# Row sums of fp32 partial sums: a product with a column of ones in place of four transposes and a reduction

## The chip, the cores and the metric

The kernel runs on one core of one Trainium2 chip. The metric is the device time in microseconds (us) from start to end of one execution; the number given for a kernel is the median of its runs. One execution is recorded by the profiler, and the traces below are from it.

## The reference

The input `x` has 8 x 1024 tokens with 512 features. With `xn` its layer norm, the layer returns `x + attn(xn) + ffn(xn)`. The attention mixes the 16 heads of one token; the feed-forward part is what the change touches:

```python
def _ternary_linear(x, w):
    alpha = jnp.mean(jnp.abs(w))
    w_t = jnp.sign(w) * (jnp.abs(w) > 0.5 * alpha).astype(w.dtype)
    w_q = w + jax.lax.stop_gradient(w_t - w)
    d = x.shape[-1]
    rms = jnp.sqrt(jnp.sum(x * x, axis=-1, keepdims=True)) / jnp.sqrt(jnp.asarray(d, x.dtype))
    x_norm = x / (rms + EPS)
    return jnp.einsum('bsd,fd->bsf', x_norm, w_q)
h = jax.nn.gelu(_ternary_linear(x, w_up), approximate=False)
return _ternary_linear(h, w_down)
```

`w_up` is 2048 x 512 and `w_down` 512 x 2048. For the second call the sum over 2048 features of the squares of `h` is needed for each token; the kernel multiplies the output of the down projection by the inverse root of it at the end.

## The kernel before

The 8192 tokens are worked in 16 groups `s` of 512 tokens, each of four tiles of 128 tokens (`TILES = 4`). Each engine has its own program, with the order written out by hand and semaphores between them; the loop over the groups is the same on each.

TensorE's `group` runs, for the four tiles `n`, the projections of K, Q and V (`project`, L290, 12 matmuls of 128x512 each), the two small steps of the attention (`scores`, L320, and `weigh`, L331, 64 fp32 matmuls of 32x32 each, placed on four slices of 32 partitions in turn), and four of the 16 feature blocks of the up projection (`up`, L308, 8 matmuls each into the PSUM banks `ud[0]` and `ud[1]`). Then `down` (L347) takes the four tiles one after the other, 32 matmuls each, tile `i` into bank `ud[i % 2]`. During tile 0, whose bank is `ud[0]`, bank `ud[1]` is free, and three things are put between the parts of tile 0: `scores` of tile 3 behind `g == 1`, `turn_sums` behind `g == 5` and `weigh` of tile 3 behind `g == 7`.

ScalarE (ACT) takes Gelu out of PSUM (L782), copies it to f16 (L795) and squares it (L788). VectorE (DVE) adds two squared blocks (`h_squares`, L599), and GpSimd (POOL) adds the results up (`h_add`, L898) into `hacc`, 128 partitions of 512 fp32: partition p holds, for each of the 512 tokens, the sum of squares of 16 of the 2048 features. What is left is the sum over partitions. For it:

- `turn_sums` (PE, L352 to L358) waits for the last Gelu and the last `hacc`, turns the four 128x128 blocks of `hacc` with fp32 transposes into `ud[1]`, which then has tokens on partitions, and signals `ss_turned`.
- `sum_squares` (DVE, L616) waits for `ss_turned`, reduces each 128x128 block to one column of `h_sum` (128x4), and signals `ss_ready`. On DVE it stands behind `h_squares(s, 7)`, `ln_stats` and `ln_var` of the next group, and ahead of `ln_scale`.
- `h_pow` (POOL, L879) takes the root, behind `ln_pow` (L875) of the next group. `h_gains` (DVE, L624 to L628) makes the gain, and `final` (DVE, L634) applies it to each tile's down projection and adds the rest; SP then stores the tile.
- `down` of tile 1 waits for `ss_ready` (L342) before it writes to `ud[1]`, and tiles 2 and 3 wait for `final` of the tile two before.

In the same stretch DVE, ACT and POOL prepare the next group's input (`normalise` L524, `x_hi` L759, `x_lo` L883), and SP turns it with DMA transposes (L221) for the next group's projections. At the start POOL's `prepare` (L854) fills the constants; `consts_made` counts four of them, and PE and DVE wait for the count (L313, L324, L389, L412).

Of the kernel before, what the change touches and what calls it, by code (L numbers as in the profile page):

```python
# [23 lines left out]
ALU = mybir.AluOpType  # L24
ACT = mybir.ActivationFunctionType
AX = mybir.AxisListType
F32 = mybir.dt.float32
# [3 lines left out]
P = 128  # L31
# [27 lines left out]
def layer_kernel(nc, x, w_qkv, b_qkv, w_up, w_down, out):  # L59
# [5 lines left out]
    TILES = 4  # L65
# [11 lines left out]
    with ExitStack() as ctx:  # L77
        def sb(name, shape, dt):
            return ctx.enter_context(nc.sbuf_tensor(name, shape, dt))

        def psum(name, shape, dt):
            return ctx.enter_context(nc.psum_tensor(name, shape, dt))

        def sem(name):
            return ctx.enter_context(nc.semaphore(name))
# [8 lines left out]
        ident32 = sb("ident32", [P, P], F32)  # L94
        same_token = sb("same_token", [P, D], F32)
        parity = sb("parity", [P, 2], F32)
        half = sb("half", [P, 2 * TILES], F32)
        cst = sb("cst", [P, 24], F32)
        parts = sb("parts", [P, 16], F32)
        g_parts = sb("g_parts", [P, 16], F32)  # L100
# [13 lines left out]
        h_sum, h_root, h_gain = (hn[:, n, :] for n in range(3))  # L114
# [18 lines left out]
        hT, hf, hsq, hpart, hacc, xres = (work[n] for n in ("hT", "hf", "hsq", "hpart", "hacc", "xres"))  # L133
# [5 lines left out]
        ud = [psum(f"ud{n}", [P, GT], F32) for n in range(2)]  # L139
# [22 lines left out]
        consts_made = sem("consts_made")  # L162
# [31 lines left out]
        ss_turned, ss_ready, ss_root = sem("ss_turned"), sem("ss_ready"), sem("ss_root")  # L194
# [4 lines left out]
        def wait_if_any(engine, semaphore, value):  # L199

            if not isinstance(value, int) or value > 0:
                engine.wait_ge(semaphore, value)
# [46 lines left out]
        def _(pe):  # L249
# [60 lines left out]
                last.then_inc(up_done, 1)  # L310

            def scores(s, i):
                pe.wait_ge(consts_made, 4)  # L313
                pe.wait_ge(kT_ready, 4 * s + i + 1)
                pe.wait_ge(qT_ready, 4 * s + i + 1)
                wait_if_any(pe, af_ready, 4 * s + i)
                for n in range(OCT):
                    for q in range(4):
                        own = slice(D * q, D * (q + 1))
                        last = pe.matmul(sc[own, n], KT[own, i % 2, n], QT[own, i % 2, n], start=True, stop=True)  # L320
                last.then_inc(sc_done, 1)

            def weigh(s, i):
                pe.wait_ge(consts_made, 4)  # L324
                pe.wait_ge(af_ready, 4 * s + i + 1)
                pe.wait_ge(vT_ready, 4 * s + i + 1)
                wait_if_any(pe, o1_ready, 4 * s + i)
                for n in range(OCT):
                    for q in range(4):
                        own = slice(D * q, D * (q + 1))  # L330
                        last = pe.matmul(ov[own, n], af[own, i % 2, n], VT[own, i % 2, n], start=True, stop=True)  # L331
                last.then_inc(av_done, 1)
# [19 lines left out]
            def turn_sums(s):  # L352

                pe.wait_ge(gelu_done, 16 * s + 16)
                pe.wait_ge(hacc_ready, 7 * s + 7)
                for i in range(TILES):
                    last = pe.transpose(ud[1][:, i * P:(i + 1) * P], hacc[:, i * P:(i + 1) * P], ident32[:])  # L357
                last.then_inc(ss_turned, 1)  # L358

            def group(s, more, begun=False):  # L360

                for n in range(4):
                    if begun and n == 1:
                        pe.wait_ge(wt_out, 32)
                    if n or not begun:
                        project(s, n, 0, 1)
                    if n >= 1:
                        scores(s, n - 1)
                    if n or not begun:
                        up(s, 4 * n)  # L370
                        project(s, n, 1, 0)
                        up(s, 4 * n + 1)
                    if n >= 1:
                        weigh(s, n - 1)
                    project(s, n, 2, 2)
                    up(s, 4 * n + 2)
                    up(s, 4 * n + 3)

                for i in range(TILES):
                    for g in range(PAIRS):  # L380
                        down(s, i, g)
                        if i == 0 and g == 1:
                            scores(s, 3)
                        if i == 0 and g == 5:
                            turn_sums(s)
                        if i == 0 and g == 7:
                            weigh(s, 3)

            pe.wait_ge(consts_made, 4)  # L389
            for i in range(TILES):  # L390
                turn_x(i)
            pe.wait_ge(xT_ready, TILES)
# [16 lines left out]
        def _(dve):  # L409
            def own_token():  # L410

                dve.wait_ge(consts_made, 4)  # L412
                dve.tensor_reduce(parity[:], ident32[:].rearrange("p (a u) -> p u a", u=2), AX.X,
                                  ALU.add).then_inc(same_token_ready, 1)
                dve.wait_ge(same_token_ready, 1)
                dve.tensor_scalar(same_token[:].rearrange("p (a u) -> p a u", u=2),
                                  parity[:].unsqueeze(1).broadcast_to([P, D // 2, 2]), 1.0, None,
                                  ALU.mult).then_inc(same_token_ready, 1)
                dve.wait_ge(same_token_ready, 2)
# [195 lines left out]

            def sum_squares(s):  # L616
                dve.wait_ge(ss_turned, s + 1)
                dve.tensor_reduce(h_sum, ud[1][:].rearrange("p (i f) -> p i f", i=TILES), AX.X,
                                  ALU.add).then_inc(ss_ready, 1)

            def h_gains(s):
                dve.wait_ge(ss_root, s + 1)
# [230 lines left out]
        def _(pool):  # L853
            def prepare():  # L854
                pool.memset(ident32[:], 1.0).then_inc(consts_step, 1)
                pool.memset(ident[:], 1.0).then_inc(consts_step, 1)
                pool.memset(minus_ident[:], -1.0).then_inc(consts_step, 1)
                pool.memset(half[:], 0.5).then_inc(consts_made, 1)
                pool.wait_ge(consts_step, 3)
                pool.affine_select(out=ident32[:], in_=ident32[:], compare_op=ALU.is_equal, fill=0.0, base=0,  # L860
                                   pattern=[[-1, P]], channel_multiplier=1).then_inc(consts_made, 1)
                pool.affine_select(out=ident[:], in_=ident[:], compare_op=ALU.is_equal, fill=0.0, base=0,
                                   pattern=[[-1, P]], channel_multiplier=1).then_inc(consts_made, 1)
                pool.affine_select(out=minus_ident[:], in_=minus_ident[:], compare_op=ALU.is_equal, fill=0.0, base=0,
                                   pattern=[[-1, P]], channel_multiplier=1).then_inc(consts_made, 1)
# [88 lines left out]
```

## Time and profile before

| | |
|---|---|
| median of 3 runs | 1629.63 us (1628.27 to 1630.41) |
| the profiled execution | 1628.89 us |
| its span, first to last instruction | 1627.2 us |
| busy TensorE (matmul) / weight loads | 97% / 49% |
| busy VectorE / ScalarE / GpSimd | 65% / 44% / 21% |
| instructions | 53034 |
| granted TensorE clock, mean | 1.00 |

The span is about 1.7 us shorter than the execution; that part lies ahead of the first and behind the last instruction. PE stands for TensorE's matmuls and PEld for its weight loads, which overlap with them. A matmul's record is longer than its distance to the next one, because matmuls are pipelined and their ends are modelled; how long one holds up the next is read from the starts. In a group of lines the last figure is the engine's idle time just before these instructions, and what ended it.

### The profile page before, as it was taken

The numbers are of one execution on the slowest core, as the hardware profiler recorded it, in microseconds if no ns is written. First come the engines' busy times: TensorE is split into PE (matmuls) and PEld (weight loads), VectorE is DVE, ScalarE is ACT, GpSimd is POOL, SyncE is SP. The second block draws the span as 40 slices with busy tenths as digits, with TensorE's granted clock in tenths as the row PEclk, the third lists the DMA queues.
The fourth block names the chain that finished last, engine by engine and source line by source line (L and its number), as shares of the span: only waits on it lengthen the run. The fifth ranks groups of instructions, "written<-read, shape, count | busy, mean of one in ns | idle before, by whom it ended". The sixth has DMA issues, their size and how long they took to land.

```text
span 1627.2 us, 53034 instructions
## 1 busy us (share of the span) xinstructions
PE 1583.2 (97%) x23136; PEld 791.9 (49%) x23136; DVE 1050.9 (65%) x1738; ACT 721.7 (44%) x884; POOL 344.9 (21%) x286
## 2 busy tenths in 40 slices
PE   1999999999999999999999999999999999999999
PEld 0654554545445454554545445454554545545454
DVE  6875775757567475775757667475775757667473
ACT  4852634526254351634526254351634526354351
POOL 2022131221312122121221312122121221312120
PEclk9999999999999999999999999999999999999999
DMA  8002001020210202001020110202001020110200
GB/s 329 2 28 53 28 22 39 24 54 28 48 35 2 54 28 54 28 20 36 28 54 28 46 36 2 54 28 54 28 16 40 28 54 28 39 43 2 53 3 27
DMA packets 84657, 65.25 MB, mean 40 GB/s; under 512 B 64848, under 2 KB 64848, under 8 KB 83920
## 3 DMA queue, kind: packets, MB, share of 16 engines
q1 hardware_dynamic: 84432, 61.62, 13.0%
q8 instruction: 218, 3.57, 0.9%
q14 instruction: 7, 0.06, 0.0%
HBM read 29.10 MB, written 16.78 MB: 28 GB/s over the span
## 4 chain that ended last, share of the span: by engine, by line
PE 97%; issue 1%; DVE 1%; ACT 0%; DMA 0%; POOL 0%; DVEq 0%
PE proj L290 31%; PE ud L308 28%; PE ud L347 27%; PE sc L320 5%; PE ov L331 5%; PE ud L357 0%; PE tp L265 0%; DMA x_next<-in_L_attn_x_dram 0%; ACT wdT L750 0%; DVE xf L524 0%; DVE parts L424 0%; PE sc L265 0%; PE ov L265 0%; DVE stats L482 0%; POOL root L875 0%
## 5 line engine op out<-in xcount | busy, mean ns | idle before, releaser
L290 PE MATMUL proj<-wq,xT 128*128 128x512 f16 x2304 | 531.5, 380 | 19.8 <-issue 19.5
L308 PE MATMUL ud<-xT,wuT 128*128 128x512 f16 x2048 | 473.8, 379 | 0.8 <-ACT region L782 0.8
L347 PE MATMUL ud<-wdT,region 128*128 128x512 f16 x2048 | 452.8, 379 | 0.0
L290 PEld LDWEIGHTS proj<-wq,xT 128*128 128x128 f16 x2304 | 221.0, 98 | 286.0 <-issue 28.5
L898 POOL TENSOR_TENSOR region<-region 128x512 f32<-128x512 f32 x112 | 160.0, 1429 | 812.6 <-DVE region L599 812.6
L347 PEld LDWEIGHTS ud<-wdT,region 128*128 128x128 f16 x2048 | 197.8, 98 | 231.8
L308 PEld LDWEIGHTS ud<-xT,wuT 128*128 128x128 f16 x2048 | 196.3, 98 | 233.2 <-ACT region L782 1.3
L782 ACT ACTIVATE region<-ud 128x512 f32<-128x512 f32 x256 | 152.6, 597 | 340.6 <-PE ud L308 339.9
L592 DVE SCALAR_TENSOR_TENSOR region<-region 128x1024 f16<-128x1024 f32 x128 | 156.8, 1225 | 188.4 <-ACT region L795 188.3
L530 DVE SCALAR_TENSOR_TENSOR region<-proj,ln,bias 128x512 f32<-128x512 f32 x192 | 141.6, 738 | 89.9 <-PE proj L290 89.9
L634 DVE SCALAR_TENSOR_TENSOR region<-ud,hn,region 128x512 f32<-128x512 f32 x64 | 48.0, 751 | 224.7 <-PE ud L347 224.1
L800 ACT ACTIVATE region<-region 128x512 f32<-128x512 f32 x64 | 40.4, 632 | 257.9 <-DVE region L541 257.9
L759 ACT CAST xs<-xf 128x512 f16<-128x512 f32 x60 | 35.6, 617 | 241.7 <-DVE xf L524 163.2
L795 ACT ACTIVATE region<-region 128x1024 f16<-128x1024 f32 x128 | 135.3, 1057 | 4.9
L788 ACT ACTIVATE region<-region 128x1024 f32<-128x1024 f32 x128 | 133.3, 1041 | 0.0
L888 POOL TENSOR_TENSOR region<-region,kinv 128x512 f32<-128x512 f32 x64 | 67.1, 1048 | 247.1 <-DVE kinv L549 247.1
L883 POOL TENSOR_TENSOR xs<-xf,xs 128x512 f16<-128x512 f32 x64 | 73.3, 1156 | 118.0 <-ACT xs L759 111.9
L320 PEld LDWEIGHTS sc<-region 32*32 32x32 f32 x8192 | 76.5, 104 | 30.1 <-issue 29.4
L331 PEld LDWEIGHTS ov<-region 32*32 32x32 f32 x8192 | 75.2, 104 | 27.1 <-issue 27.1
L320 PE MATMUL sc<-region 32*32 32x32 f32 x8192 | 84.9, 193 | 1.7 <-issue 1.7
L599 DVE TENSOR_TENSOR region<-region 128x512 f32<-128x512 f32 x128 | 85.2, 666 | 0.0
L782 ACT ACT_TABLE_LOAD x64 | 82.1, 1283 | 1.1
(102 smaller groups left out, 1055.8 us busy)
## 6 DMA issues: line engine op xcount, KB each, us to landing
x_next<-in_L_attn_x_dram SPq DMA_DIRECT2D x16, 1024.0 KB, 6.0
out_dram<-region SPq DMA_DIRECT2D x64, 256.0 KB, 2.2
region<-in_L_ffn_w_up_dram SPq DMA_DIRECT2D x4, 1024.0 KB, 17.7
region<-in_L_ffn_w_down_dram SPq DMA_DIRECT2D x4, 1024.0 KB, 14.8
region<-in_L_attn_W_qkv_dram SPq DMA_DIRECT2D x4, 768.0 KB, 9.1
xT<-xs SPq DMA_TRANSPOSE x60, 3.3
bias<-in_L_attn_b_qkv_dram SPq DMA_DIRECT2D x1, 768.0 KB, 12.3
```

Of the source, the lines that this page charges most:

```text
L290: last = pe.matmul(proj[n % 2][:], xT[:, part, c, i * P:(i + 1) * P], wq16[:, wpart, c, col * C:(col + 1) * C], start=(k == 0), stop=(k == ...
L308: last = pe.matmul(ud[f % 2][:], wuT[:, c, f * P:(f + 1) * P], xT[:, part, c, :], start=(c == 0 and part == 0), stop=(c == CC - 1 and part ...
L320: last = pe.matmul(sc[own, n], KT[own, i % 2, n], QT[own, i % 2, n], start=True, stop=True)
L331: last = pe.matmul(ov[own, n], af[own, i % 2, n], VT[own, i % 2, n], start=True, stop=True)
L347: last = pe.matmul(ud[i % 2][:], hT[:, part, f, i * P:(i + 1) * P], wdT[:, f, :], start=(f == 0 and part == 0), stop=(f == FC - 1 and part ...
L530: dve.scalar_tensor_tensor(out=dst, in0=proj[n % 2][:], scalar=gain[:, i:i + 1], in1=bias[:, col], op0=ALU.mult, op1=ALU.add).then_inc(pro ...
L592: dve.scalar_tensor_tensor(out=dst[1], in0=hp, scalar=H_SCALE, in1=dst[0], op0=ALU.mult, op1=ALU.subtract).then_inc(hlo_ready, 1)
L599: dve.tensor_tensor(hpart[:, p % 2], hsq[:, 0], hsq[:, 1], ALU.add).then_inc(hpart_ready, 1)
L782: act.activation(hf[:, p % 2, (f % 2) * GT:(f % 2 + 1) * GT], ud[f % 2][:], ACT.Gelu, scale=1.0 / X_SCALE).then_inc(gelu_done, 1)
L788: act.activation(hsq.rearrange("p a b -> p (a b)"), hf[:, p % 2], ACT.Square).then_inc(hsq_ready, 1)
L795: act.activation(hT[:, 0, 2 * p:2 * p + 2].rearrange("p a b -> p (a b)"), hf[:, p % 2], ACT.Copy, scale=H_SCALE).then_inc(hhi_ready, 1)
L898: pool.tensor_tensor(hacc, hpart[:, 0] if p == 1 else hacc, hpart[:, p % 2], ALU.add).then_inc(hacc_ready, 1)
```

## The change

The transposes become plain fp32 matmuls: each 128x128 block of `hacc` is the stationary side, one column of ones, `one_col`, the moving side, and the product is one column of `ud[1]`: for each token the sum over the 128 partitions. `sum_squares` then copies these four columns into `h_sum` in place of reducing 128x512. `one_col` is filled by one more memset in `prepare`, and the count of `consts_made` becomes five.

```diff
+        one_col = sb("one_col", [P, 1], F32)
...
             def scores(s, i):
-                pe.wait_ge(consts_made, 4)
+                pe.wait_ge(consts_made, 5)
...
                 for i in range(TILES):
-                    last = pe.transpose(ud[1][:, i * P:(i + 1) * P], hacc[:, i * P:(i + 1) * P], ident32[:])
+                    last = pe.matmul(ud[1][:, i:i + 1], hacc[:, i * P:(i + 1) * P], one_col[:], start=True, stop=True)
                 last.then_inc(ss_turned, 1)
...
             def sum_squares(s):
                 dve.wait_ge(ss_turned, s + 1)
-                dve.tensor_reduce(h_sum, ud[1][:].rearrange("p (i f) -> p i f", i=TILES), AX.X,
-                                  ALU.add).then_inc(ss_ready, 1)
+                dve.tensor_scalar(h_sum, ud[1][:, 0:TILES], 1.0, None, ALU.mult).then_inc(ss_ready, 1)
...
                 pool.memset(half[:], 0.5).then_inc(consts_made, 1)
+                pool.memset(one_col[:], 1.0).then_inc(consts_made, 1)
                 pool.wait_ge(consts_step, 3)
```

The same raised count stands in `weigh`, ahead of the first `turn_x` and in `own_token`.

## Rows read from the trace of the kernel before

**Rows 1.** The page: span, and the chain that ended last by engine.

```profile
span 1627.2 us, 53034 instructions
...
PE 97%; issue 1%; DVE 1%; ACT 0%; DMA 0%; POOL 0%; DVEq 0%
```

**Rows 2.** Groups by line: busy us, mean ns, idle us before them and releaser.

```profile
L290 PE MATMUL proj<-wq,xT 128*128 128x512 f16 x2304 | 531.5, 380 | 19.8 <-issue 19.5
L308 PE MATMUL ud<-xT,wuT 128*128 128x512 f16 x2048 | 473.8, 379 | 0.8 <-ACT region L782 0.8
L347 PE MATMUL ud<-wdT,region 128*128 128x512 f16 x2048 | 452.8, 379 | 0.0
```

**Rows 3.** Groups by line, shapes apart: the fp32 matmuls and weight loads.

```profile
L331 PE MATMUL ov<-region 32*32 32x32 f32 x8192 | 82.4, 193 | 0.0
...
L331 PEld LDWEIGHTS ov<-region 32*32 32x32 f32 x8192 | 75.2, 104 | 27.1 <-issue 27.1
...
L357 PE MATMUL ud<-ident,region 128*128 128x128 f32 x64 | 9.6, 273 | 0.0
...
L357 PEld LDWEIGHTS ud<-ident,region 128*128 128x128 f32 x64 | 8.0, 141 | 3.1
```

**Rows 4.** Timeline, TensorE, last group: start us, us, engine, line.

```profile
1599.33 0.38 PE L347 MATMUL ud<-wdT,region 128*128 128x512 f16 x1
1599.55 0.27 PE L357 MATMUL ud<-ident,region 128*128 128x128 f32 x1
...
1599.88 0.10 PEld L347 LDWEIGHTS ud<-wdT,region 128*128 128x128 f16 x1
...
1599.98 0.38 PE L347 MATMUL ud<-wdT,region 128*128 128x512 f16 x1
```

**Rows 5.** Timeline, first group, around `turn_sums`.

```profile
132.08 0.60 PE L357 MATMUL ud<-ident,region 128*128 128x128 f32 x4
...
133.29 0.68 DVE L618 TENSOR_REDUCE hn<-ud 128x4 f32<-128x512 f32 x1
133.46 1.69 POOL L875 TENSOR_TENSOR root<-var,half 128x8 f32<-128x8 f32 x1 [2.66 <-DVE var L499]
...
134.34 1.29 PE L331 MATMUL ov<-region 32*32 32x32 f32 x128
135.13 1.01 POOL L879 TENSOR_TENSOR hn<-hn,half 128x4 f32<-128x4 f32 x1
```

**Rows 6.** Timeline, start of the run: first and last of 32 matmuls of L265.

```profile
46.24 0.22 PE L265 MATMUL tp<-ident,region 128*128 128x128 f16 x1
...
47.97 0.22 PE L265 MATMUL ov<-minus_ident,wdT 128*128 128x128 f16 x1
```

**Rows 7.** TensorE at `weigh`; the windows row ends with clock, DMA share, GB/s.

```profile
134.03 0.38 PE L347 MATMUL ud<-wdT,region 128*128 128x512 f16 x1
...
135.55 0.11 PEld L347 LDWEIGHTS ud<-wdT,region 128*128 128x128 f16 x2
...
134.34:135.55 1.21, 1.21 (x129) 1.17 (x128) 0.33 (x2) 0.00 (x0) 1.21 (x2) 1.00 0.00 0
```

**Rows 8.** Groups by line: the reduction and a 128x4 operation of DVE.

```profile
L618 DVE TENSOR_REDUCE hn<-ud 128x4 f32<-128x512 f32 x16 | 11.0, 685 | 2.8 <-PE ud L357 2.7
...
L517 DVE TENSOR_SCALAR ln<-ln,cst 128x4 f32<-128x4 f32 x16 | 3.6, 222 | 0.0
```

**Rows 9.** Timeline, the last `final` of the run.

```profile
1623.95 0.75 DVE L634 SCALAR_TENSOR_TENSOR region<-ud,hn,region 128x512 f32<-128x512 f32 x1 [6.16 <-PE ud L347]
```

**Rows 10.** Timeline, the change from the second to the third group.

```profile
246.07 2.66 SPq L221 DMA_TRANSPOSE xT<-xs  x2
...
254.01 2.76 PE L290 MATMUL proj<-wq,xT 128*128 128x512 f16 x12
```

**Rows 11.** Timeline, the first microseconds.

```profile
1.22 0.10 POOL L858 MEMSET half<- 128x8 f32 x1
...
6.54 2.47 DVE L482 BATCH_NORM_STATS2 stats<-x_next 128x6 f32<-128x512 f32 x4 [3.59 <-DMA x_next<-in_L_attn_x_dram]
```

More of the change, by code:

```diff
@@ L323, in weigh @@
             def weigh(s, i):
-                pe.wait_ge(consts_made, 4)
+                pe.wait_ge(consts_made, 5)
                 pe.wait_ge(af_ready, 4 * s + i + 1)
@@ L387, in group @@
                             weigh(s, 3)
-            pe.wait_ge(consts_made, 4)
+            pe.wait_ge(consts_made, 5)
             for i in range(TILES):
@@ L410, in own_token @@
             def own_token():
-                dve.wait_ge(consts_made, 4)
+                dve.wait_ge(consts_made, 5)
                 dve.tensor_reduce(parity[:], ident32[:].rearrange("p (a u) -> p u a", u=2), AX.X,
```

## The prediction

> **What bounds the kernel now.** I read the page first, from the busy shares to the chain that ended last. TensorE is busy 97% of a span of 1627.2 us, and the chain gives PE 97% too, nearly all of it the three dense lines L290, L308 and L347 [rows 1, 2]. Then I read the groups by line, for the idle time in front of each. The 6,400 dense matmuls had 19.8, 0.8 and 0.0 us of idle time before them, and the first figure lies in the one-time start [rows 2]. So TensorE is late everywhere and the other engines wait for it. From this follows the rule for the sum: time that the change adds to or takes from TensorE's stream counts in full, 16 times, once for each group of 512 tokens. Time on DVE, ACT, POOL or the queues counts only if it makes TensorE wait, which it nowhere does in the steady part.
>
> **What goes away on TensorE.** Line 357 has 64 fp32 matmuls (four transposes for each of 16 groups) and 64 weight loads [rows 3]. Their busy sum, 9.6 us, is no price, because matmuls overlap. The price is how far they push the next matmul back, and for this I read the starts in the last group. The last dense matmul of L347 starts at 1599.33, the first transpose at 1599.55 (a normal distance of 0.22), and the next dense matmul at 1599.98 [rows 4]. So four transposes take 0.43 us, or 108 ns each, and 16 groups 6.9 us.
>
> Which of the two, load or matmul, sets these 108 ns? The load behind the block, an f16 load for a dense matmul, starts at 1599.88, just when the fourth transpose starts by this pace (1599.55 + 3 x 0.108 = 1599.87), and its matmul follows 0.10 us later [rows 4]. So a load runs under the matmul ahead of it. Elsewhere f16 loads of the same 128x128 shape keep up with a pace of 56 ns: 32 matmuls of L265, the first at 46.24 and the last at 47.97 [rows 6]. The f16 load behind the block could have let its matmul go after 56 ns and didn't, so it was the fourth transpose matmul that took the 0.10 us, and of an fp32 load of 128 columns the trace only says that it fits into 108 ns.
>
> **What comes in its place on TensorE.** Each call is now a plain fp32 matmul with 128 columns of `hacc` as weights and one column of ones as the moving side. A plain fp32 matmul is two records, where the fp32 transpose is one: `weigh` calls 64 matmuls for each of 64 token tiles, 4096 in all, and its line 331 has 8192 [rows 3]. So there will be 8 loads of 128x128 and 8 matmuls of 128x1 per group. The matmul of one column should be short: dense matmuls follow at 0.22 us with 512 columns [rows 4] and at 56 ns with 128 [rows 6]. And in `weigh`, where four slices of 32 partitions take turns, one slice's fp32 pair of load and matmul (32 columns each) comes every (1.29 - 0.193)/127 x 4 = 0.035 us [rows 3, 5]. So the load decides.
>
> No row shows a dense fp32 load at its own pace. Nearest rows, for the time from one pair to the next:
> - From below: 35 ns, the pair with 32 columns. I take this as the floor.
> - Near: 56 ns, the f16 load of 128 columns [rows 6], which is a bound on that load and may be nearer its matmul's pace.
> - Scaled: the load's record is 104 ns at 32 columns and 141 ns at 128 [rows 3], so 96 more columns add 37 ns. Added to the floor of 35 that is 72 ns.
> - From above: 108 ns, the transpose's pace, if its load and its matmul happened to be equally long.
> - Far above: 141 ns, load records end to end, if a load can't run ahead under a matmul of one column.
>
> I take 64 ns, the middle of the near and the scaled value, because the records' lengths are the only rows that tell fp32 loads of two widths apart. The block then is seven such distances, and an eighth in which the f16 load of the next dense matmul has only a one-column matmul to hide under: 56 ns. That gives 7 x 64 + 56 = 504 ns against 430, +0.07 us per group and **+1.2 us** for 16. The ends: pace 35 gives 301 ns, -0.13 per group, -2.1 us; pace 72 gives 560 ns, +2.1 us; pace 108 gives 812 ns, +0.38 per group, +6.1 us; pace 141 gives 7 x 141 + 98 = 1085 ns, +10.5 us. The first new load costs nothing: it hides under the last dense matmul as the transpose's does now. If it didn't, the entry into `weigh` prices it: its matmul starts 0.31 us after the last dense one where 0.22 is normal, 0.09 too much [rows 5, 7], 1.4 us over 16 groups.
>
> The row of L357's load (141 ns against 104 for 32 columns) shows no pace by itself, only a difference of 37 ns for 96 columns, and that speaks for a fast load [rows 3]. A rule of the Trainium skill speaks against the change here: its page TensorE: Matmul & The Clock Gate, section LDWEIGHTS (loading the stationary operand), puts a load at its columns divided by 1.2 per ns, 107 ns for 128, and the section Weight-path perf modes of the same page leaves fp32 out of the fast weight load; by that the sum would be +6.0 us. No run here shows yet whether it holds.
>
> **On VectorE.** `sum_squares` now copies 128x4 from PSUM in place of the reduction of 128x512. The reduction took 685 ns, and the slowest 128x4 operation in SBUF takes 222 [rows 8]. So about 0.46 us less per group, 7.4 us over the run (between that and nothing, as reading four columns of PSUM isn't in the trace), all hidden. What takes it up: in groups with a successor POOL is still at `ln_pow` (133.46 to 135.15) when the sum is ready at 133.97, so `h_pow` starts at 135.13 either way [rows 5]. TensorE's own wait for the sum, ahead of tile 1's down projection, is met at 133.97 while it gets there at 135.55 [rows 5, 7]; without that cover the 0.46 us would be a gain. Since the sum also starts later if the matmuls take longer, DVE's side matters too: it reaches the sum at 133.29 and the transposes end at 132.08 + 0.60 = 132.68, so there is 0.6 us of cover against a delay of at most 0.66, and 1.6 us more before TensorE asks for it [rows 5, 7]. In the last group `final` of tile 0 can come 0.5 us earlier, but the end is set by tile 3: `final` at 1623.95, released by TensorE after 6.16 us of idle DVE [rows 9]. Nothing there moves the end. Nor does the next group's start: the last turned tiles of one such group are issued at 246.07 to 248.73, and the first projection starts only at 254.01 [rows 10].
>
> **At the start.** One more memset on POOL, 0.10 us by its neighbour's row, ahead of the masks that DVE's `own_token` waits for. Behind that DVE is idle for 3.59 us until `x_next` lands [rows 11]. Price zero; without this cover 0.10 us. The raised count on `consts_made` adds no wait later on. Nothing is moved past another queue.
>
> **Sum.** The profiled execution took 1628.89 us, its span 1627.2; with +1.2 it is 1630.1. The median of the runs is 0.74 above that execution, so I give 1629.63 + 1.2 = 1630.8.
>
> **The rivals.**
> - **The load takes as long as the transpose's whole period** (slower): per group 0.38 us more, +6.1, 1635.7. It decides from a pace of about 83 ns on, where the loss passes 3.3 us. For it: twice as many full fp32 loads, with nothing long to hide under. Against it: the two records' lengths, and that nothing in the trace needs so slow a load. The rule of the Trainium skill named above would have it so.
> - **Load and matmul don't overlap** (slower): +10.5 to +11.9 us, 1640.1 to 1641.5. For it: after the last matmul of `weigh` (134.34 + 1.29 - 0.19 = 135.44) the next load starts only at 135.55 [rows 5, 7], so a load doesn't always run ahead. Against it: fp32 transpose loads do [rows 4], and the exception changes from 32x32 to 128x128.
> - **Load as short as the 32-column one**: pace 35, -2.1 us, 1627.5; still inside what counts as no change. A gain over 3.3 us needs a pace under 24 ns, below every row.
> - **The change does nothing that can be seen**, because the shorter reduction is hidden and the block stays as long: the likeliest case itself, told apart from it only by the starts.
> - **The clock falls** because the array is thinly used (slower): the granted clock is 1.00 through `weigh`, which is just as thin for 1.2 us [rows 7]. Little for it.
>
> **Chances.** Likeliest (paces 50 to 83 ns): 0.55. Short load: 0.06, and beyond its row 0.03. Transpose's period: 0.27. No overlap: 0.07. Clock: 0.02. About 0.2%, 3.3 us, is what a measurement of this kernel can tell from no change. Faster: 0.03. Within: 0.55 + 0.06 = 0.61. Slower: 0.27 + 0.07 + 0.02 = 0.36. The range runs from the short load, 1627.4, to the pace of 108 with the entry exposed, 1629.6 + 6.1 + 1.4 = 1637.1; it leaves out 0.12. The likeliest case alone is 1629 to 1633.
>
> **What would show it.** In the trace after: line 357 with 128 matmuls and 128 loads (128x1 and 128x128); in the last group the distance from its first matmul to the next dense one, 0.50 us (0.81 for the second case, 1.09 for the third, 0.30 for the short load); L618 at about 0.2 us; L879 not earlier except in the last group; the idle time before L308 and L347 still near zero; granted clock 1.00. I am wrong if that distance isn't 0.45 to 0.63, or if TensorE waits for something at L347.

## The result, and the profile after

The changed kernel takes 1633.88 us (median of 12 runs, 1631.43 to 1635.6), the kernel before 1629.34 us (12 runs): 4.5 us more, a ratio of 1.0029 with a 95% interval of 1.0021 to 1.0037. It is slower by a little more than the 0.2% that the prediction set as the bound. The profiled execution took 1634.23 us.

The page, span and the chain that ended last by engine, against [rows 1]:

```profile
span 1632.5 us, 53163 instructions
...
PE 97%; issue 1%; DVE 1%; ACT 0%; DMA 0%; POOL 0%; DVEq 0%
```

The groups by line of the changed kernel (busy us, mean ns, idle before and its releaser), which answer to [rows 2, 3, 8]. All line numbers are one higher:

```profile
L291 PE MATMUL proj<-wq,xT 128*128 128x512 f16 x2304 | 531.7, 381 | 20.4 <-issue 20.2
L309 PE MATMUL ud<-xT,wuT 128*128 128x512 f16 x2048 | 473.9, 379 | 0.8 <-ACT region L782 0.8
L348 PE MATMUL ud<-wdT,region 128*128 128x512 f16 x2048 | 452.8, 379 | 0.0
...
L358 PEld LDWEIGHTS ud<-one_col,region 128*128 128x128 f32 x128 | 16.8, 192 | 2.3
...
L358 PE MATMUL ud<-one_col,region 128*128 128x1 f32 x128 | 15.2, 240 | 0.0
...
L619 DVE TENSOR_SCALAR hn<-ud 128x4 f32<-128x4 f32 x16 | 2.5, 158 | 3.9 <-PE ud L358 3.6
```

The dense lines are what they were. Two records per call have come as foreseen, 128 of them. The load's record is 192 ns long, where the transpose's was 141, for the same 128x128 fp32 block. And VectorE's instruction has gone from 685 to 158 ns.

The timeline of the last group (start us, us, engine, line), which answers to [rows 4]:

```profile
1604.29 0.38 PE L348 MATMUL ud<-wdT,region 128*128 128x512 f16 x1
1604.50 0.28 PE L358 MATMUL ud<-one_col,region 128*128 128x1 f32 x2
...
1604.50 0.95 PE L358 MATMUL ud<-one_col,region 128*128 128x1 f32 x8
...
1605.20 0.18 PEld L348 LDWEIGHTS ud<-wdT,region 128*128 128x128 f16 x1
...
1605.31 0.38 PE L348 MATMUL ud<-wdT,region 128*128 128x512 f16 x1
```

From the first fp32 matmul to the next dense one it is 1605.31 - 1604.50 = 0.81 us, against 0.43 to 0.44 before. The first two matmuls start 28 ns apart (the first record is 0.17 us long, and two together reach 0.28), six more follow at 112 ns, and the dense matmul 0.11 us after the last: 0.03 + 6 x 0.112 + 0.11 = 0.81. All 16 groups have the same distances within 1 ns. So TensorE's block costs 16 x (0.810 - 0.437) = 6.0 us more. That is somewhat more than the medians differ by; what can be said of the rest follows below.

### The profile page after: what moved, and what is told of

Its sections match the earlier page's. It is cut to its first block, busy times and chain, and to the rows that moved or that the text cites. A ratio compares the mean times of both kernels' runs of the same rounds, so it can differ in the third digit from the quotient of the medians.

```text
span 1632.5 us, 53163 instructions
## 1 busy us (share of the span) xinstructions
PE 1588.5 (97%) x23200; PEld 798.6 (49%) x23200; DVE 1043.0 (64%) x1738; ACT 721.6 (44%) x884; POOL 344.5 (21%) x287
## 4 chain that ended last, share of the span: by engine, by line
PE 97%; issue 1%; DVE 1%; ACT 0%; DMA 0%; POOL 0%; DVEq 0%
PE proj L291 31%; PE ud L309 27%; PE ud L348 27%; PE sc L321 5%; PE ov L332 5%; PE ud L358 1%; PE tp L266 0%; DMA x_next<-in_L_attn_x_dram 0%; ACT wdT L750 0%; DVE xf L525 0%; DVE parts L425 0%; PE ov L266 0%; PE sc L266 0%; DVE stats L483 0%; POOL root L876 0%
## 5 line engine op out<-in xcount | busy, mean ns | idle before, releaser
L291 PE MATMUL proj<-wq,xT 128*128 128x512 f16 x2304 | 531.7, 381 | 20.4 <-issue 20.2
L309 PE MATMUL ud<-xT,wuT 128*128 128x512 f16 x2048 | 473.9, 379 | 0.8 <-ACT region L782 0.8
L348 PE MATMUL ud<-wdT,region 128*128 128x512 f16 x2048 | 452.8, 379 | 0.0
L348 PEld LDWEIGHTS ud<-wdT,region 128*128 128x128 f16 x2048 | 197.9, 98 | 231.7
```

Source lines behind the costliest of these rows:

```text
L291: last = pe.matmul(proj[n % 2][:], xT[:, part, c, i * P:(i + 1) * P], wq16[:, wpart, c, col * C:(col + 1) * C], start=(k == 0), stop=(k == ...
L309: last = pe.matmul(ud[f % 2][:], wuT[:, c, f * P:(f + 1) * P], xT[:, part, c, :], start=(c == 0 and part == 0), stop=(c == CC - 1 and part ...
L348: last = pe.matmul(ud[i % 2][:], hT[:, part, f, i * P:(i + 1) * P], wdT[:, f, :], start=(f == 0 and part == 0), stop=(f == FC - 1 and part ...
```

## The experiments

Each ran beside the kernel before on the same chip, and its ratio is against that kernel there, whose median was 1632.2 us for E1 to E4, 1629.7 for E5 to E7, 1630.8 for E8 to E11 and 1631.2 for E12. E1 to E12 are names only; they stand here in the order of the argument. "Issue" as a releaser means that the engine waited for nothing that the views of the profile name. The distance from one start to the next is called the pace.

**Is VectorE's saving worth anything? (E1, E2)** Two kernels, each with one half of the change. In E1 the matmuls are new and VectorE's instruction is as long as before:

```diff
-                dve.tensor_scalar(h_sum, ud[1][:, 0:TILES], 1.0, None, ALU.mult).then_inc(ss_ready, 1)
+                dve.tensor_reduce(h_sum, ud[1][:, 0:TILES].unsqueeze(2).broadcast_to([P, TILES, P]), AX.X,
+                                  ALU.add).then_inc(ss_ready, 1)
```

> TensorE has the eight new matmuls, VectorE keeps an instruction as long as the old reduction (it reduces 128x512 elements, each of the four columns read 128 times; the root's factor takes that back). Theory A (only TensorE's block counts, 0.81 us against 0.44 in each of 16 groups): the same time as the changed kernel, 4 to 6 us above the kernel before, L619 near 0.68 us, the block still 0.81 us. Theory B (the trace's blocks say +6.0 us but the medians +4.7, and the missing 1.3 us are given back by VectorE's shorter instruction): 1.3 us more than the changed kernel, so about 6 us above the kernel before.

Measured: 1634.92 us, 1.0019 (1.0010 to 1.0028), 3.1 us above the kernel before by the ratio (2.8 by the medians, less than the 4 to 6 expected, with an interval of 1.6 to 4.6), the block 0.81 us, VectorE's instruction 690 ns. It isn't above the changed kernel's 1.0029, so theory B falls. E2 is the other half, the transposes with the short copy:

```diff
-                dve.tensor_reduce(h_sum, ud[1][:].rearrange("p (i f) -> p i f", i=TILES), AX.X,
-                                  ALU.add).then_inc(ss_ready, 1)
+                dve.tensor_scalar(h_sum, ud[1][:, 0:TILES], 1.0, None, ALU.mult).then_inc(ss_ready, 1)
```

> The transposes stay, VectorE copies four columns in place of the long reduction. It leaves out the sum over the 128 partitions (one column of each turned block stands for it), so it is for the time alone. Theory A (VectorE's saving is hidden): within 1 us of the kernel before. Theory B (the shorter instruction gives 1.3 us back): 1.3 us faster than the kernel before, 0.9992.

Measured: 1631.31 us, 1.0002 (0.9993 to 1.0011). The shorter instruction gives nothing that can be measured: theory B's 0.9992 lies just outside. So what the change costs is on TensorE.

**Load or matmul? (E4)** A longer moving side leaves the load as it is:

```diff
-        one_col = sb("one_col", [P, 1], F32)
+        one_col = sb("one_col", [P, D], F32)
...
-                    last = pe.matmul(ud[1][:, i:i + 1], hacc[:, i * P:(i + 1) * P], one_col[:], start=True, stop=True)
+                    last = pe.matmul(ud[1][:, i * D:(i + 1) * D], hacc[:, i * P:(i + 1) * P], one_col[:], start=True, stop=True)
```

> The moving side has 32 columns of ones in place of one, so the matmul is longer and the load is unchanged. Theory A (the load sets the pace): pace 112 ns as in the changed kernel, block 0.81 to 0.84 us, the same time as the changed kernel. Rival D (the pace is the load and the matmul one after the other, or the matmul alone): 64 more passes of a column, some 27 ns, on each of 8 pairs, 0.2 us a block, 3.5 us above the changed kernel.

Measured: 1637.26 us, 1.0031 (1.0020 to 1.0042). Its timeline, last group:

```profile
1608.42 0.97 PE L358 MATMUL ud<-one_col,region 128*128 128x32 f32 x8
1609.23 0.38 PE L348 MATMUL ud<-wdT,region 128*128 128x512 f16 x1
```

The block is 1609.23 - 1608.42 = 0.81 us, as with one column. A matmul 32 times as wide costs nothing, so the columns that the matmul streams don't set the pace. (That each plain fp32 pair has a fixed time of 112 ns, whatever its load, is still possible here; it is rival C of E6 and E3.)

**A cheaper load (E5).** The last addition on GpSimd writes f16, and the ones are f16:

```diff
-        one_col = sb("one_col", [P, 1], F32)
+        one_col = sb("one_col", [P, 1], F16)
+        hacc16 = sb("hacc16", [P, GT], F16)
...
-                    last = pe.matmul(ud[1][:, i:i + 1], hacc[:, i * P:(i + 1) * P], one_col[:], start=True, stop=True)
+                    last = pe.matmul(ud[1][:, i:i + 1], hacc16[:, i * P:(i + 1) * P], one_col[:], start=True, stop=True)
...
-                pool.tensor_tensor(hacc, hpart[:, 0] if p == 1 else hacc, hpart[:, p % 2],
+                pool.tensor_tensor(hacc16[:] if p == 7 else hacc, hpart[:, 0] if p == 1 else hacc, hpart[:, p % 2],
```

> The last addition on GpSimd writes the partial sums as f16 (the squares are scaled by 1/256 to fit, and the root's factor takes it back), and the column of ones is f16, so each of the four calls is one record with an f16 load. Theory A (the load sets the pace, and an f16 load of 128 columns takes 56 ns or less): four pairs and the next dense load take 28 + 2 x 56 + 56 = 0.20 to 0.28 us a block against 0.44 in the kernel before, 2.5 to 4 us faster than it. If an f16 load without a long matmul above it takes 112 ns as the fp32 one does: 28 + 2 x 112 + 112 = 0.36 us, 1 us faster.

Measured: 1624.47 us, 0.9970 (0.9958 to 0.9982), 5.2 us faster than the kernel before and the fastest version by time. Its timeline, last group:

```profile
1595.09 0.24 PE L359 MATMUL ud<-one_col,hacc 128*128 128x1 f16 x4
1595.19 1.67 PE L349 MATMUL ud<-wdT,region 128*128 128x512 f16 x7
```

The block is 0.10 us: four pairs of a full f16 load and a one-column matmul at 24 to 30 ns, half of what was expected. I had allowed 56 ns for such a load, because [rows 6] had no shorter distance; with a one-column matmul the pace of the same load is 25 ns, so there it wasn't the load that set it. The block saves 16 x (0.437 - 0.104) = 5.3 us, and 5.2 were measured. Two things change at once here, the type of the load and the number of pairs (4 in place of 8); the pace of one pair is what tells of the load, and 25 ns is a bound on it.

This is also where the rule weighed in the prediction can be compared. The pairs with an fp32 load of 128 columns follow at 112 ns in this case and those with an f16 load at 25. The Trainium skill (TensorE: Matmul & The Clock Gate, section LDWEIGHTS (loading the stationary operand)) would have 107 for both: the trace agrees for fp32, nearly, and not for f16. The Trainium skill (the same page, section Weight-path perf modes — Fast Weight Load (FWL) and DoubleRow) gives full-width loads other than fp32 a fast path, about two times as measured there; here it is a factor of 4.5.

One distance doesn't fit "each load has its price". An f16 load that stands behind a plain fp32 matmul isn't at 25 ns: in the changed kernel, in E4 and in E6 the dense matmul comes 0.11 us after the last fp32 one, in E3 0.10. Why the first f16 load behind fp32 is slow no run shows.

**Cover for the loads (E6).** Each call stands behind a dense matmul of its own:

```diff
-                        if i == 0 and g == 5:
-                            turn_sums(s)
...
+                        if turns and part == 0:
+                            turn_sums(s, f - 12)
```

> The four calls are not in one block but each behind another dense matmul of tile 0's down projection (first half of feature blocks 12 to 15), so that a 216 ns matmul covers the first of its two loads. Theory A (what the change costs is loads that nothing covers): each call costs 28 + 112 = 140 ns, four 0.56 us against 0.81 in one block, 4 us less than the changed kernel, about 2 us above the kernel before. Rival C (a fixed 112 ns for each fp32 record): 0.9 us a group, as the changed kernel or 1 us above it.

Measured: 1632.14 us, 1.0014 (1.0005 to 1.0023), 2.5 us above the kernel before. Its timeline, last group, the first of the four calls:

```profile
1602.13 0.28 PE L362 MATMUL ud<-one_col,region 128*128 128x1 f32 x2
1602.27 0.59 PE L349 MATMUL ud<-wdT,region 128*128 128x512 f16 x2
```

0.14 us from a call's first matmul to the dense one behind it, 0.56 for four, as expected. Both fp32 loads of a call are then hidden but for 28 ns, and what is left is the 0.11 us before the dense matmul, as behind the block. Rival C, which wanted 0.9 us, is out.

**Quarter loads (E3).** 16 calls of 32 columns each, each into its own 32 partitions:

```diff
-                for i in range(TILES):
-                    last = pe.matmul(ud[1][:, i:i + 1], hacc[:, i * P:(i + 1) * P], one_col[:], start=True, stop=True)
+                for n in range(GT // D):
+                    own = slice(D * (n % 4), D * (n % 4 + 1))
+                    last = pe.matmul(ud[1][own, n // 4:n // 4 + 1], hacc[:, n * D:(n + 1) * D], one_col[:],
+                                     start=True, stop=True)
```

> The same sums from 16 matmuls per group, each with 32 of the 128 columns of a block as weights and its own 32 partitions of the output: 32 records of load and matmul, the same number of weight columns in all. Theory A (the 112 ns from one pair to the next are the load's, 0.87 ns per column): 28 ns a pair or less, so the block is at most 0.9 us and as short as 0.3 us if loads of different columns overlap, plus 0.1 to 0.2 us for the change of tile shape; the time is between 1 us below and 9 us above the kernel before. Rival C (112 ns are a fixed time of a plain fp32 matmul, whatever its weights): 32 x 112 = 3.6 us a block, 50 us above the kernel before.

Measured: 1626.46 us, 0.9967 (0.9955 to 0.9979), 5.7 us faster, and that is more than theory A allows. Its timelines, last group and around 420 us:

```profile
1596.97 0.43 PE L359 MATMUL ud<-one_col,region 128*32 128x1 f32 x32
1597.33 1.04 PE L348 MATMUL ud<-wdT,region 128*128 128x512 f16 x4
...
420.63 1.29 PE L321 MATMUL sc<-region 32*32 32x32 f32 x128
```

The block is 0.36 us: the 32 pairs start 6 to 12 ns apart, one distance of 32 ns aside, and the dense matmul 0.10 us after the last. So the loads for different columns overlap, and a fixed 112 ns for each plain fp32 pair is excluded. But the entry to the block costs 0.31 us where 0.22 is normal (the 16 entries come to 4.95 us in the trace), so it saves nothing against the transposes: 0.36 + 0.31 against 0.44 + 0.22. The gain is elsewhere. In the kernel before the same stretch of `scores` looks like this:

```profile
420.33 1.10 PE L320 MATMUL sc<-region 32*32 32x32 f32 x106
421.94 0.38 PE L320 MATMUL sc<-region 32*32 32x32 f32 x22 [0.50 <-issue]
```

TensorE stops for a while after the 106th of the 128 records of tile 3, and nothing that the timeline names releases it. All 14 passes of the loop in the kernel before have this gap, always at the 106th record, 4.1 us in total. In the changed kernel it stands at the 102nd, in 11 passes, 3.0 us. With quarter loads it is gone. The group of `scores` sums it up for each kernel, busy us and idle us: 82.3 + 0.0 is a run without gaps. On the chip of E3 the transposes' program (E2) has 85.0 + 3.5 there, 6.2 us more, which covers the 5.7 us.

```profile
L321 PE MATMUL sc<-region 32*32 32x32 f32 x8192 | 82.3, 193 | 0.0
```

That is the quarter loads. The changed kernel:

```profile
L321 PE MATMUL sc<-region 32*32 32x32 f32 x8192 | 84.4, 193 | 1.3 <-issue 1.3
```

The kernel before:

```profile
L320 PE MATMUL sc<-region 32*32 32x32 f32 x8192 | 84.9, 193 | 1.7 <-issue 1.7
```

The changed kernel has four pairs more ahead of this place in TensorE's program, and its gap is four records earlier: a fixed place of the program, then. Theory F says that TensorE waits there for the next piece of its program.

The page's DMA queue q8, called "instruction", lets one look at this. It moves packets of 16,384 bytes. Ahead of the gap shown above the kernel before has one that starts between 419.4 and 419.5 us (packets, MB, share of 16 engines in this window):

```profile
q8 instruction: 1, 0.02, 66.2%
```

66.2% of 16 engines for 0.1 us is 1.06 us, so the packet lands at about 420.5, and TensorE goes on at 421.94, 1.4 us later. It is so everywhere: the ten traces with gaps in `scores` of tile 3 have 108 of them, and in all 108 a packet landed 1.2 to 1.6 us before TensorE went on. In the quarter loads the 79th record, which stands at the same place of the program, comes 6.7 to 7.0 us after the landing in the 14 passes of the loop, and there is no gap. So these gaps end with a fetch of instructions: where it comes early they are absent, where it comes late TensorE waits. What fills the 1.2 to 1.6 us behind the landing, and what starts a packet early or late, the trace doesn't tell.

**A shift alone (E8, E9, E10).** Small matmuls, put into TensorE's idle first microseconds, move the whole program and touch nothing in the groups. E8 is the kernel before with 28 of them:

```diff
             pe.wait_ge(consts_made, 4)
+            for n in range(28):
+                pe.matmul(ud[1][:, 0:1], ident[:], ident[:, 0:1], start=True, stop=True)
```

> The kernel before, with 28 matmuls of 128x1 put ahead of everything on TensorE, in its idle first microseconds; nothing in the groups is changed, but each later instruction of TensorE stands 56 places further on in its program. Found in the traces: the 14 groups of the loop have one gap each in scores of tile 3, of 0.15 to 0.7 us, always at the 106th of its 128 records in the kernel before and always at the 102nd in the changed kernel, whose program is 4 pairs longer ahead of it; in the kernel with quarter loads (28 pairs longer) it is gone, and that one was 5.4 us faster although its block took no less time than the transposes. Theory F (TensorE waits there for the next piece of its program, at a fixed place of it): the gap is gone, 4 us faster than the kernel before, 0.9975. Rival G (quarter loads themselves are worth 5 us): no change, 1.000.

Measured: 1688.38 us, 1.0352 (1.0337 to 1.0366). The gap is gone (`scores` at 82.3 + 0.0, as above), and I didn't foresee what came instead. Its group of the projections:

```profile
L290 PE MATMUL proj<-wq,xT 128*128 128x512 f16 x2304 | 550.8, 390 | 62.8 <-issue 62.8
```

The timeline at the head of one pass, and two stretches of it with the granted clock:

```profile
256.96 4.24 PE L290 MATMUL proj<-wq,xT 128*128 128x512 f16 x12 [3.55 <-issue]
```

```profile
256.90:260.00 3.10, 3.04 (x8) 1.13 (x9) 0.00 (x0) 0.00 (x0) 0.00 (x0) 0.50 0.02 5
260.00:263.00 3.00, 3.00 (x16) 1.35 (x15) 1.70 (x3) 0.00 (x0) 0.00 (x0) 1.00 0.00 0
```

At the head of 13 passes of the loop TensorE stands still for 3.1 to 3.7 us, again released by nothing that the timeline names: 62.8 - 19.8 = 43.0 us more idle time than in [rows 2]. After each stop the granted clock is 0.50 for a few us, the lower of the two levels (1.2 GHz), and 550.8 - 531.5 = 19.3 us of busy time come on top. Here too a packet belongs to it, one that starts between 253.8 and 253.9 us:

```profile
q8 instruction: 1, 0.02, 83.2%
```

TensorE stopped at 253.41, the packet started 0.4 us later and took 1.33 us, and the first projection came at 256.96, 1.8 us after the landing (1.5 to 1.8 us in the 13 passes). So the piece of program behind the jump back is asked for only when TensorE already stands, and this costs 15 times what the gap in `scores` did. Both waits, at the head and in `scores`, are waits for instructions. Theory F had the gap right and the total wrong (4 us faster expected, 57.6 slower measured), because it knew of only one place.

E9, the changed kernel shifted by 24, with the gap gone too:

> The changed kernel with 24 such matmuls ahead, so that scores of tile 3 stands where it does in the shifted kernel before. Theory F: the gap is gone here too, and the two differ by the block alone, 16 x (0.81 - 0.437) = 6.0 us; so 1 to 2 us above the kernel before, and 6.0 us above the shifted kernel before. Rival B2 (something else gives part of the block back): only 4 to 5 us above the shifted kernel before.

Measured: 1695.55 us, 1.0393 (1.0379 to 1.0407), 7.2 us above the shifted kernel before. With the gap absent in both, the two differ by no less than the block. That speaks against rival B2, which wanted 4 to 5 us, though with some 2.3 us of uncertainty on each of the two times it doesn't exclude it. What is above 6.0 us lies in other rows, as both have the stop at the loop's head: the projections with their idle time have 554.0 + 60.9 us against 550.8 + 62.8, and the up projection 474.8 against 473.9. E10 is the f16 sums with 28:

> The f16 sums with 28 such matmuls ahead. Theory F: its block (0.10 us against 0.44) and the vanished gap add up, -5.3 - 4 = -9 us, 0.9943 of the kernel before. Rival G: -5 us, as without the shift.

Measured: 1684.31 us, 1.0332 (1.0318 to 1.0346), with the same stop, where 9 us less than the kernel before were expected. Against the shifted kernel before it is 4.1 us faster, where the block alone gives 5.3.

**The gap brought back (E11).** The quarter loads are moved on by 100 further pairs:

> The quarter loads with 100 such matmuls ahead, 128 pairs further on than the kernel before, which is a whole piece of the program if a piece is 256 instructions. Theory F: the gap is back at the 106th record and the gain of 5.4 us is gone, the time within 2 us of the kernel before. Rival G: still about 5 us faster.

Measured: 1633.34 us, 1.0017 (1.0008 to 1.0026), 2.5 us above the kernel before, a little more than the 2 us allowed. So the gain of 5.7 us is gone, though the loops are the same. Its group of `scores`, and one of 14 gaps:

```profile
L321 PE MATMUL sc<-region 32*32 32x32 f32 x8192 | 84.8, 193 | 2.2 <-issue 2.2
```

```profile
226.95 0.38 PE L321 MATMUL sc<-region 32*32 32x32 f32 x22 [0.24 <-issue]
```

The gap is back, with 22 records behind it, so at the 106th, in all 14 passes. 128 pairs are 256 instructions, and a packet of 16,384 bytes holds so many if one takes 64 bytes, a size that I infer from the return and that no row states. The count of packets over the whole run (packets, MB, share), in the changed kernel:

```profile
q8 instruction: 218, 3.57, 0.9%
```

With quarter loads, without and with the 100 pairs ahead:

```profile
q8 instruction: 206, 3.38, 0.9%
```

```profile
q8 instruction: 219, 3.59, 0.9%
```

From one pass to the next the quarter loads take 13 packets, the kernel before 14, though the kernel before has the shorter program: where the loop lies in its pieces decides how many a pass has to fetch. The number of packets alone doesn't tell whether there is a gap in `scores`: E8, E9 and E10 have none there and take 218 too, but they have the stop at the head.

The two profiled executions, 1632.57 and 1626.35 us, differ by 6.2 us. The gaps in `scores` account for 87.0 - 82.3 = 4.7 of these and two new gaps of 0.6 us in `weigh` for 1.2.

**A small shift (E12).** The f16 sums once more:

> The f16 sums with 12 small matmuls ahead in place of 28. With 28 the gap in scores was gone in 13 of 13 passes of the loop, as theory F has it, but a new wait of about 3.7 us stood at the head of each pass. Theory F with both waits at fixed places of the program: with 12 the gap stands at the 94th record and is smaller than at the 106th (the mean was 0.29 us there, 0.27 at the 102nd, nothing at the 78th), and the head of the pass waits less than with 28; if not at all, the time is 5 to 8 us below the kernel before, 0.996. If the head's wait sets in with any shift, it is above the kernel before, by up to 50 us.

Measured: 1628.75 us, 0.9984 (0.9975 to 0.9993). Its groups of the projections and of `scores`, and the timeline of one gap:

```profile
L292 PE MATMUL proj<-wq,xT 128*128 128x512 f16 x2304 | 530.6, 380 | 25.0 <-issue 25.0
...
L322 PE MATMUL sc<-region 32*32 32x32 f32 x8192 | 83.4, 193 | 0.8 <-issue 0.8
```

```profile
909.75 0.44 PE L322 MATMUL sc<-region 32*32 32x32 f32 x30 [0.29 <-issue]
```

The gap stands at the 94th record, as expected, in 5 passes only, and `scores` is at 84.2 us in total. The loop's head already waits: 25.0 us of idle time before the projections against 20.7 without the shift. The timeline has such a wait at the head of 12 passes, of 0.2 to 0.8 us. At 2.4 us below the kernel before it is worse than the f16 sums as they were, and it meets neither of the two expected times: the head's wait has set in, but small.

**The block three times over (E7).**

```diff
-                for i in range(TILES):
+                for i in [n for r in range(3) for n in range(TILES)]:
```

> The block of four calls stands three times in a row, with the same result. Theory A (every ns of the block counts in full): 16 more pairs at 112 ns, 1.79 us a group, 28.7 us above the changed kernel, 33 to 35 us above the kernel before. Theory E (part of a longer block is given back later, as the 1.3 us between trace and medians hint, a quarter): 21 to 23 us above the changed kernel.

Measured: 1694.71 us, 1.0396 (1.0381 to 1.0412), 65.0 us above the kernel before where 33 to 35 were expected.

Its timeline, in the last group and at the head of a pass:

```profile
1664.17 2.73 PE L358 MATMUL ud<-one_col,region 128*128 128x1 f32 x24
1666.77 1.55 PE L348 MATMUL ud<-wdT,region 128*128 128x512 f16 x6
...
263.02 1.24 PE L291 MATMUL proj<-wq,xT 128*128 128x512 f16 x5 [1.46 <-issue]
```

And a stretch behind the first block (length, busy us of PE, PEld, DVE, ACT, POOL, then granted clock, DMA share, GB/s):

```profile
135.00:138.40 3.40, 3.40 (x35) 1.23 (x38) 1.87 (x12) 0.00 (x0) 1.43 (x2) 0.56 0.00 0
```

The block itself is as expected, 1666.77 - 1664.17 = 2.60 us, (2.60 - 0.44) x 16 = 34.6 us above the transposes. Two more things came with it. After a block of 2.6 us in which the array has only one-column matmuls, the granted clock fell to the lower level, here 0.56 as a mean from 135.0 to 138.4, behind 11 of the 16 blocks. And the program, longer by 16 pairs a pass, has a stop of 1.1 to 1.6 us in the first projection of 13 passes. Neither is seen in the changed kernel (clock 1.00). By the distances between TensorE's starts, the profiled execution is 68.2 us longer than that of the kernel before: 35.0 in the blocks, 20.4 in the projections, 16.7 in `weigh` and the down projection, where the clock fell, and -4.0 in `scores`. So nothing of the longer block is given back, as theory E would have it, but the total is no clean test, with two new costs in it.

## Why the prediction was right or wrong

**The time fell into the range, but it was not the likeliest case that came.** 1633.9 us lies in 1627.4 to 1637.1. I had 0.61 on no change and 0.27 on what happened: the load as slow as the transpose's period. The range held because it reached to that rival's price. The forecast had set itself a sign of being wrong, a distance outside 0.45 to 0.63 us, and the distance is 0.81: the central case is refuted, and +1.2 us was 4.5.

**The step that failed is "I take 64 ns".** I scaled the fp32 load by the lengths of two records, 104 ns for `weigh` and 141 ns for the transposes. But the second of these belonged to a transpose, and the plain fp32 load's record is 192 ns. The time from one pair to the next is 112 ns, not 64, and it goes with the load and not with the matmul: a moving side 32 times as wide changes nothing (E4), an f16 load of the same width brings it to 25 ns (E5), and fp32 loads a quarter as wide, for different columns, follow at 6 to 12 ns (E3).

**The eighth interval, taken as 56 ns,** was also mis-sized: behind a plain fp32 matmul the dense matmul comes 0.11 us later. For the rival with 108 ns that makes 54 ns too little there and 6 x 4 ns too little at the six full distances, and 80 ns too much at the first, where the two matmuls are 28 ns apart. So its 812 ns a block, against 810 measured, are right by errors that cancel: luck.

**Of the transposes, the 0.43 us a block held, but not the reading of what sets them.** I concluded that the fourth transpose's matmul took the last 0.10 us, because an f16 load could have let the dense matmul go after 56 ns. In the changed kernel the same f16 load needs 0.11 us behind an fp32 matmul of one column, which holds nothing up by its length (even 32 columns change nothing, E4). So the argument falls, and with it "of an fp32 load of 128 columns the trace only says that it fits into 108 ns". The transposes' 109 ns and the plain pairs' 112 ns lie so close that the load may set both; no run here separates load and matmul in the transposes. Had I left this open, the rival with the transpose's period would have weighed more than 0.27.

**What held besides:** the count of records, the hidden entry (the first load's record lies under the dense matmul, 1604.29 to 1604.50, and the first matmul follows at the normal distance) and the granted clock.

**VectorE's part held:** the copy takes 158 ns (222 were taken as the upper bound); the full saving is hidden, shown from both sides by E1 and E2; TensorE waits at L348 for nothing.

**The block's 6.0 us became 4.5 in the medians, which I didn't foresee.** The interval, 3.4 to 6.0, just reaches the block's price, so part may be scatter. But there is a cause with rows: TensorE's waits for instructions, which move with the program's length. In the group of `scores` the changed kernel has 85.7 us and the kernel before 86.6. On the chip of the first four experiments the transposes' program (E2) has 85.0 + 3.5 = 88.5 us, the new block's (E1, E4) 87.5 and 87.1. So 0.9 to 1.4 us less with the gap at the 102nd record, in three pairs of single executions. The two profiled executions differ by 5.3 us. By the distances between TensorE's starts the blocks give +6.0 of these, `scores` -1.0, the start of the run +0.6 and all else -0.3. That the medians' 4.5 has the same make-up is argued from these single traces, not shown.

"TensorE is late everywhere" was read from the idle time of the three dense lines, and is nearly so: in the kernel before, 0.9 of L290's 19.8 us lie at the heads of the groups and not in the start, and the page's row of `scores`, which I didn't read, has 1.7 us more. No other engine makes TensorE wait there, as the rule said; its own program does.

## What to carry to other kernels

Price a weight load by its type and mode and not by its shape alone: with few moving columns the load was the whole cost here. A type change on the stationary side (f16 partial sums at the last addition, 25 ns a pair instead of 112, one pair instead of two) gained 5.2 us where the change from transpose to product lost 4.5, at the price of coarser sums. When a kernel's loop runs dense on TensorE, compare the place and size of idle time marked "issue" in both traces, and the instruction packets just before it, before putting a difference of 0.3% down to the edit; the program's place and length alone moved this kernel by several us, and once by 58. A saving on an engine that waits for TensorE anyway, as VectorE's 0.53 us a group here, was worth nothing.

## What the runs showed of the hardware that I had not expected

- Pairs of a load and a matmul of few columns follow at 112 ns with a plain fp32 load of 128 columns, at 6 to 12 ns (one distance of 32 ns aside) with fp32 loads of 32 columns when four quarters of the array take turns, and at 24 to 30 ns with an f16 load of 128 columns. Behind a plain fp32 matmul the same f16 load costs 0.10 to 0.11 us.
- TensorE stops at fixed places of its program inside the loop: up to 0.74 us in `scores`, at the 106th, 102nd, 94th and again the 106th record when 0, 4, 12 and 128 pairs were put ahead, and once at the 86th with 20 (E7). The gap was absent with 28. It ends 1.2 to 1.6 us after a packet of instructions has landed, in 108 of 108 cases.
- At the head of the loop the same kind of stop grew to 3.1 to 3.7 us a pass with 28 pairs ahead of an unchanged loop, 1.5 to 1.8 us after the landing of a packet that had started when TensorE already stood. It didn't grow with 28 ahead and 28 more inside (quarter loads), nor with 128 and 28. What decides it is open.
- The granted clock halved for a few us behind stops of 3 us and more, and behind 11 of 16 blocks of 2.6 us of one-column matmuls, and stayed at 1.00 with the block of 0.8 us.
